# Four graph layers on one core: a relation pass that adds its sums two groups later and by halves, and an edge-MLP pass whose lift and gates move to ScalarE

## The chip, the cores and the metric

The kernel runs on one core of a Trainium2 chip. The metric is the time of one execution in microseconds (us); the median of three runs of the kernel before is 4932.7 us (4929.77 to 4935.26).

The engines are named as in the profile: PE (TensorE, matmuls; PEld its weight loads), DVE (VectorE), ACT (ScalarE), POOL (GpSimd), SP (SyncE, which issues DMAs). A "q" behind a name (DVEq) is the engine's sequencer. SBUF and PSUM are the two on-chip memories; PE writes PSUM only.

## The reference

Four graph layers run one after the other on 6250 nodes of 128 features and 106250 edges sorted by their target node: an attention layer, an edge-MLP layer, a relation layer and a second attention layer, each followed by a residual and a layer norm. The change lies in the third layer and at the end of the second. The third, cut to what matters:

```
xw  = einsum('ni,rio->rno', h, W)                  # 8 relations
msg = xw[rel, src] + bias_term[rel]
gate = sigmoid(sum(msg * gw[rel], -1) + gate_bias[rel])
agg = segment_sum(msg * gate[:, None], dst)        # 6250 nodes
x   = layernorm(x + relu(agg + h @ loop_weight))
```

## The kernel before, in words

**Groups and units.** Edges are cut into 104 groups of 1024 (8 tiles `t` of 128 edges). Each pass runs over the groups; nodes are handled in 13 units of 4 tiles of 128 nodes (the last two of 3 and 2 tiles). Unit `u` is due at group `at`: 9, 18, 26, 35, 43, 52, 60, 69, 77, 86, 94, 100 and 106, so 8.5 groups apart from the first to the eleventh.

**The order.** Each engine has its own program, written by `drive` (or `weave` on ACT): for each step it writes the stages whose lag fits (stage with lag 2 at step n works on group n-2), then the pieces of the units due at this step. Engines meet by semaphores only. Within an engine the order written is the order run.

**The relation pass (`rel_pass`).** POOL gathers eight times 128 rows of `gated_table` for each group into a ring of 8 groups (`gather`, L1327); a row holds 128 features plus one and 8 gates. DVE picks each edge's gate (`gated`, a masked reduce; L1354 to L1363) and writes eight one-hot matrices of 128 edges by 192 keys (24 nodes x 8 relations), weighed by the gate (`one_hot`, L1367). PE multiplies rows by one-hots: eight matmuls that add up to four sums of 128x192, two in each of the PSUM tiles `p_sum[0]` and `p_sum[1]` (`add_up`, L1549). DVE adds the four sums to `net.ring`, a ring of node sums in SBUF, at a position that it loads into a register for each (`add`, `value_load` L1374, L1376). There is one pair of `p_sum` tiles, so PE's group n+1 waits for DVE's adds of group n.

For a unit due at `at`, DVE writes `close` at step at+3 and `residual` at at+4; PE writes at step at+3, behind its `add_up`, the node products (`multiply`, L1570 and L1574, 4 x (1 + 8) matmuls), which `residual` (L1393) waits for. `factors` (L731 to L737) stands at at+5, `evacuate` (L1419) at at+8, behind PE's `tables` of step at+7.

The lags before are `add` 1 and `one_hot` 0, and `add` is written first:

```
drive(sh, [(add, 1), (one_hot, 0)], pieces(True))
```

**The MLP pass (`mlp_pass`)** fills `gated_table` for the relation pass. At the end of each unit ACT normalises (`outer_normalise`, L2007), DVE adds 1 to a copy in `stage` (`lift`, L1911), PE turns it, ACT copies it (`copy_new`, L2014), PE multiplies by the gate weights (`gate_product`, L2120), DVE adds the gate bias (`gate_logits`, L1916), ACT takes a tanh (`bend`, L2019), DVE halves and shifts it (`gates`, L1921), and SP stores the unit.

Of the kernel before, what the change touches and what calls it, by code (L numbers as in the profile page):

```python
# [23 lines left out]
P = 128  # L24
F = 128
# [135 lines left out]
class Net:  # L161


    def __init__(self, nc, ctx, sh, ins, out):
# [23 lines left out]
        self.rel_gate = sb("rel_gate", [P, R])  # L188
        self.rel_gate_bias = sb("rel_gate_bias", [P, R])
        self.fast_base = sb("fast_base", [P, sh.NG])  # L190
# [1057 lines left out]
def rel_pass(net):  # L1248


    nc, sh, a = net.nc, net.sh, net.ins
    names = ["always", "weights_in", "onehot", "masked", "weighed", "summed", "copied", "spread", "added", "closed", "index_in", "pool_passed", "sp_passed", "dve_passed", "act_passed", "pe_passed",
             "x_turned", "xt_ready", "node_product", "variance", "rooted", "factors", "normed", "new_turned", "new_ready", "tab_product",
             "tab_done", "kept", "stored0", "stored1", "bound", "bound_all"]
    with phase(net, names, ["gathered"], RING) as s:
# [66 lines left out]
        @s.block.gpsimd  # L1322
        def _(pool):
            def gather(n):
                wait(pool, s.summed, n - RING + 1)
                for t in given(sh, n):
                    pool.indirect_dma_start(  # L1327
                        out=rows[:, n % RING, t, :], out_offset=None, in_=net.gated_table[:, :],
                        in_offset=bass.IndirectOffsetOnAxis(ap=net.src_i[:, n, t:t + 1], axis=0),
                    ).then_inc(s.gathered[n % RING], 16)  # L1330

            def gather_slow(g):
                pool.wait_ge(s.index_in, (g + 1) * 48)
# [12 lines left out]
            pick(pool, net, fast, slow, net.near)  # L1346
            pool.wait_ge(s.bound, 1)
            nc.gpsimd.partition_all_reduce(most_all[:, :], most[:, :], P, MAX_OVER_PARTITIONS).then_inc(s.bound_all, 1)

        @s.block.vector  # L1350
        def _(dve):
# [7 lines left out]
            def one_hot(n):  # L1359
# [117 lines left out]
            def fast():  # L1477
                drive(sh, [(add, 1), (one_hot, 0)], pieces(True))

# [62 lines left out]
        def _(pe):  # L1542
            def add_up(n):

                pe.wait_ge(s.onehot, n + 1)
                wait(pe, s.added, n)
                for t in range(T):
                    w = t * PAIRS // T
                    end = nc.tensor.matmul(p_sum[w // 2][:, w % 2, 0:KEYS], rows[:, n % RING, t, 0:F], hot[:, n % HALF, t, :],  # L1549
                                           start=(t % (T // PAIRS) == 0), stop=(t % (T // PAIRS) == T // PAIRS - 1))  # L1550
                end.then_inc(s.summed, 1)

# [64 lines left out]
def mlp_pass(net):  # L1617
# [5 lines left out]
             "x_turned", "xt_ready", "node_product", "joined", "inner_rooted", "inner_factored", "inner_normed", "node_scaled", "activated",  # L1623
             "rejoined", "outer_rooted", "outer_factored", "normed", "lifted", "new_turned", "new_copied", "gate_product", "gate_logits", "curved", "tab_done",
             "index_in", "pool_passed", "sp_passed", "dve_passed", "act_passed", "pe_passed"]
    with phase(net, names, ["gathered"], RING, ["operands_in", "hot_in"], HALF, ["stored"], 2) as s:
# [32 lines left out]
        pu = s.ps("pu", [P, UNIT, P])  # L1659
        logit = s.sb("logit", [P, UNIT, R])  # L1660
        curve = s.sb("curve", [P, UNIT, R])
# [39 lines left out]
        def _(sp):  # L1701
# [23 lines left out]
            def load_unit_weights(unit):  # L1725
# [9 lines left out]
                for to, of in [(net.rel_w[:, :, :], a["L2_gnn_W"].rearrange("r i o -> i r o")),  # L1735
                               (rel_b[:, :, :], a["L2_gnn_bias_term"].unsqueeze(0)),
                               (gw, a["L2_gnn_gate_weight"].rearrange("r o q -> (r o q)").partition_broadcast(P).rearrange("p (r o) -> p r o", r=R)),
                               (net.rel_gate_bias[:, :], a["L2_gnn_gate_bias"].rearrange("r q -> (r q)").partition_broadcast(P))]:
                    sp.dma_start(to, of).then_inc(s.rel_in, 16)
# [4 lines left out]

            pieces = [(load_unit_weights, WEIGHTS_FIRST), (store_table, OfTable(4 + HALF))]

# [45 lines left out]
        def _(dve):  # L1792
# [113 lines left out]

            def lift(unit):
                m, k = unit.tiles, unit.u % 2
                dve.wait_ge(s.normed, unit.u + 1)
                wait(dve, s.stored[k], 16 * (unit.u // 2))  # L1910
                nc.vector.tensor_scalar(stage[:, k, 0:m, 0:F], net.x[:, tiles_of(unit), :], 1.0, None, ALU.add).then_inc(s.lifted, 1)  # L1911

            def gate_logits(unit):
                m = unit.tiles
                dve.wait_ge(s.gate_product, unit.u + 1)
                nc.vector.tensor_tensor(logit[:, 0:m, :], p_gate(unit)[:, 0:m, :], over_tiles(net.rel_gate_bias[:, :], m, R), ALU.add).then_inc(s.gate_logits, 1)  # L1916

            def gates(unit):
                m = unit.tiles
                dve.wait_ge(s.curved, unit.u + 1)  # L1920
                nc.vector.tensor_scalar(stage[:, unit.u % 2, 0:m, F:GATED], curve[:, 0:m, :], 0.5, 0.5, ALU.mult, ALU.add)  # L1921
                dve.drain().then_inc(s.tab_done, 1)

            steps = [(copy_w2t, WEIGHTS_FIRST + 2), (lambda unit: lift_weights(unit, 0), WEIGHTS_FIRST + 4), (lambda unit: lift_weights(unit, 1), WEIGHTS_FIRST + 5),
                     (fold_gates, WEIGHTS_FIRST + 6), (join, 6), (inner_factors, 8), (node_affine, 9), (residual, 11), (outer_factors, 13),
                     (lift, NORMED_AT), (gate_logits, OfTable(2)), (gates, OfTable(4))]
            nc.vector.memset(minus[:, :], -1.0)
            nc.vector.memset(eps[:, :], EPS)
            nc.vector.memset(w1e[:, :, :], 0.0)
# [24 lines left out]
        def _(act):  # L1954
# [60 lines left out]

            def bend(unit):

                act.wait_ge(s.gate_logits, unit.u + 1)
                nc.scalar.activation(curve[:, 0:unit.tiles, :], logit[:, 0:unit.tiles, :], ACT.Tanh, scale=0.5).then_inc(s.curved, 1)  # L2019

            def fast():
                weave(sh, [(inner_normalise, 9, True), (outer_normalise, NORMED_AT, True), (lambda unit: copy_new(unit, True), OfTable(1), True), (square, 0, False),
                           (inner_root, 7, True), (outer_root, 12, True), (gelu, 1, False), (node_gelu, 10, True), (bend, OfTable(3), True), (copy_x, 2, True)])

            def slow():
                slow_visits(act, sh, slow_group, None)
                drive_units(sh, [(copy_x, 2), (inner_root, 7), (inner_normalise, 9), (node_gelu, 10), (outer_root, 12), (outer_normalise, NORMED_AT),
                                 (lambda unit: copy_new(unit, False), OfTable(1)), (bend, OfTable(3))])
            pick(act, net, fast, slow)

        @s.block.tensor
        def _(pe):
# [45 lines left out]
            def turn_x(unit, fast):  # L2078
# [5 lines left out]
                else:  # L2084
                    wait(pe, s.joined, unit.u)
                    wait(pe, s.gate_logits, early_up_to(unit.u - 2 if fast else unit.u - 1))
                for t in range(unit.tiles):
# [18 lines left out]
            def turn_new(unit, fast):  # L2106
                pe.wait_ge(s.lifted, unit.u + 1)
                if unit.late:
                    pe.wait_ge(s.pre, 2 * sh.NG)
                    wait(pe, s.gate_logits, unit.u - 1)  # L2110
                else:
# [115 lines left out]
```

## Time and profile before

| | |
|---|---|
| median of three runs | 4932.7 us |
| the profiled execution | 4932.65 us, its span 4930.9 us |
| granted PE clock, mean of the span | 0.719 |
| first attention pass: first window | 0 to 1113 us |
| MLP pass: first gather to the next pass's first | 1122.4 to 2255.9 us |
| relation pass: its first gather to the next pass's first | 2255.9 to 3855.4 us |
| second attention pass | 3855.4 us to the end |

The passes can be told apart by POOL's gathers, which have a line each (L865, L1762, L1327). A row of the timeline gives the start, the length, engine, line, operation, out<-in and count, and in brackets how long the engine had been idle before it, with what ended this. A clock of 1.00 is 2.4 GHz, one of 0.50 is 1.2 GHz; a mean between them is a mix of both.

### The profile page before, as it was taken

The numbers are of one execution on the slowest core, as the hardware profiler recorded it, in microseconds if no ns is written. First come the engines' busy times: TensorE is split into PE (matmuls) and PEld (weight loads), VectorE is DVE, ScalarE is ACT, GpSimd is POOL, SyncE is SP. The second block draws the span as 40 slices with busy tenths as digits, with TensorE's granted clock in tenths as the row PEclk, the third lists the DMA queues.
The fourth block names the chain that finished last, engine by engine and source line by source line (L and its number), as shares of the span: only waits on it lengthen the run. The fifth ranks groups of instructions, "written<-read, shape, count | busy, mean of one in ns | idle before, by whom it ended". The sixth has DMA issues, their size and how long they took to land. (4 is left out here: it accounts for less than half of the span.)

```text
span 4930.9 us, 56065 instructions
## 1 busy us (share of the span) xinstructions
PE 3180.4 (64%) x15914; PEld 2923.8 (59%) x15914; DVE 2866.6 (58%) x6664; ACT 1243.1 (25%) x3270; POOL 3169.7 (64%) x3336
## 2 busy tenths in 40 slices
PE   5777777776888888882444444444445577777776
PEld 4766676665777777772444343434445466666675
DVE  5555555556989999984334444444443456556555
ACT  0011010115888888881000000000000011111111
POOL 5777777766777777746754554554540577777775
PEclk7666666667999999996667676766767666666656
DMA  6555555545555555532211111111110344444442
GB/s 181 168 164 168 172 167 171 166 131 165 174 171 172 173 172 171 174 111 53 56 45 39 41 41 39 40 41 40 39 38 3 101 111 113 113 110 116 111 112 72
DMA packets 283848, 548.18 MB, mean 111 GB/s; under 512 B 108232, under 2 KB 163275, under 8 KB 283516
## 3 DMA queue, kind: packets, MB, share of 16 engines
q0 software_dynamic: 119664, 283.58, 22.6%
q1 hardware_dynamic: 156940, 256.65, 15.9%
q10 hardware_dynamic: 6912, 4.13, 0.3%
q8 instruction: 135, 2.21, 0.2%
q14 instruction: 197, 1.61, 0.1%
HBM read 469.24 MB, written 74.85 MB: 110 GB/s over the span
## 5 line engine op out<-in xcount | busy, mean ns | idle before, releaser
L865 POOL DMA_INDIRECT rows<-gat_table,src_i x1662 | 1570.3, 945 | 521.2 <-issue 518.1
L1327 POOL DMA_INDIRECT rows<-gated_table,src_i x831 | 784.8, 944 | 672.5 <-PE p_sum L1549 418.3
L1549 PE MATMUL p_sum<-hot,rows 128*128 128x192 f32 x1664 | 486.1, 474 | 866.4 <-DVE hot L1367 866.4
L1549 PEld LDWEIGHTS p_sum<-hot,rows 128*128 128x128 f32 x1664 | 456.8, 299 | 891.3 <-DVE hot L1367 891.3
L1762 POOL DMA_INDIRECT rows<-mlp_table,src_i x831 | 791.1, 952 | 289.2 <-issue 288.3
L1170 PE MATMUL p_adc<-adw,hot_t 128*128 128x8 f32 x3328 | 646.5, 332 | 501.0 <-DVE hot_t L905 500.5
L1170 PEld LDWEIGHTS p_adc<-adw,hot_t 128*128 128x128 f32 x3328 | 632.4, 292 | 564.1 <-DVE hot_t L905 562.0
L1178 PE MATMUL p_sum<-rows,hot 128*128 128x133 f32 x3328 | 745.3, 411 | 3.1 <-DVE rows L931 2.9
L1178 PEld LDWEIGHTS p_sum<-rows,hot 128*128 128x128 f32 x3328 | 700.8, 312 | 4.1 <-DVE rows L931 3.9
L1376 DVE TENSOR_TENSOR acc_t<-acc_t,p_sum 128x192 f32 x416 | 147.4, 354 | 767.4 <-PE p_sum L1549 493.2
L2052 PE MATMUL p_sum<-hot,rows 128*128 128x128 f32 x3328 | 449.6, 300 | 174.8 <-ACT rows L1971 174.8
L2052 PEld LDWEIGHTS p_sum<-hot,rows 128*128 128x128 f32 x3328 | 433.7, 214 | 208.7 <-ACT rows L1971 207.7
L911 DVE TENSOR_TENSOR z<-rows,p_adc 128x32 f32<-128x32 f32 x208 | 39.1, 188 | 745.6 <-DMA rows<-gat_table,src_i 723.2
L1110 ACT COPY sums<-p_sum 128x133 f32<-128x133 f32 x208 | 56.5, 272 | 1604.1 <-PE p_sum L1178 1604.1
L2035 PE MATMUL p_pre<-w1e,eat 128*128 128x256 f32 x1664 | 385.5, 385 | 23.6 <-DVEq L1943 21.4
L1961 ACT ACTIVATE junk<-rows 128x256 f32<-128x256 f32 x832 | 335.4, 404 | 120.2 <-DVE rows L1797 113.1
L2035 PEld LDWEIGHTS p_pre<-w1e,eat 128*128 128x128 f32 x1664 | 312.4, 193 | 69.0 <-issue 26.9
L1803 DVE SCALAR_TENSOR_TENSOR rows<-rows,stats,p_affine 128x256 f32<-128x256 f32 x832 | 335.1, 475 | 9.0 <-issue 0.8
L1367 DVE TENSOR_SCALAR hot<-p_keys,key,gate 128x192 f32<-128x192 f32 x832 | 330.1, 469 | 9.2 <-issue 1.2
L1797 DVE TENSOR_TENSOR rows<-rows,p_pre 128x1024 f32<-128x1024 f32 x208 | 247.4, 1217 | 65.6 <-PE p_pre L2035 55.3
L931 DVE TENSOR_TENSOR rows<-rows,p_weight 128x1024 f32<-128x1024 f32 x208 | 253.0, 1216 | 35.9 <-ACT p_weight L1105 35.4
L905 DVE TENSOR_TENSOR hot_t<-drow,p_adc 128x1024 f32<-128x1024 int32 x208 | 253.9, 1221 | 16.0 <-issue 0.4
(288 smaller groups left out, 3545.8 us busy)
## 6 DMA issues: line engine op xcount, KB each, us to landing
drow<-in_dst_rows SPq DMA_DIRECT2D x208, 512.0 KB
hot_table<-hot SPq DMA_DIRECT2D x104, 512.0 KB, 2.9
hot<-hot_table SPq DMA_DIRECT2D x104, 512.0 KB, 4.1
rows<-gat_table,src_i POOLq DMA_INDIRECT x1662
eat<-in_edge_t SPq DMA_DIRECT2D x104, 128.0 KB, 4.2
rows<-mlp_table,src_i POOLq DMA_INDIRECT x831, 2.9
rows<-gated_table,src_i POOLq DMA_INDIRECT x831, 2.5
gat_table<-tab SPq DMA_DIRECT2D x23, 274.0 KB, 3.4
```

The source lines that it names most:

```text
L865: pool.indirect_dma_start(out=rows[:, n % RING, t, :], out_offset=None, in_=net.gat_table[:, :], in_offset=bass.IndirectOffsetOnAxis(ap=ne ...
L905: nc.vector.tensor_tensor(hot_t[:, k, :], drow[:, half, :], p_base.broadcast_to([P, GE]), ALU.is_equal).then_inc(s.turned_onehot, 1)
L1170: end = nc.tensor.matmul(p_adc[k][:, t, 0:2 * H], hot_t[:, k, t * P:(t + 1) * P], adw[:, half, :], start=True, stop=True)
L1178: end = nc.tensor.matmul(p_sum[:, 0:SUMS], hot[:, n % HALF, t, :], rows[:, n % RING, t, 0:SUMS], start=(t == 0), stop=(t == T - 1))
L1327: pool.indirect_dma_start(out=rows[:, n % RING, t, :], out_offset=None, in_=net.gated_table[:, :], in_offset=bass.IndirectOffsetOnAxis(ap= ...
L1367: end = nc.vector.tensor_scalar(hot[:, n % HALF, t, :], p_keys[:, :], key[:, n, t:t + 1], gate[:, n % 2, t:t + 1], ALU.is_equal, ALU.mult)
L1549: end = nc.tensor.matmul(p_sum[w // 2][:, w % 2, 0:KEYS], rows[:, n % RING, t, 0:F], hot[:, n % HALF, t, :], start=(t % (T // PAIRS) == 0) ...
L1762: pool.indirect_dma_start(out=rows[:, n % RING, t, :], out_offset=None, in_=net.mlp_table[:, :], in_offset=bass.IndirectOffsetOnAxis(ap=ne ...
L1803: nc.vector.scalar_tensor_tensor(rows[:, slot, t, :], rows[:, slot, t, :], stats[:, slot, 1, t:t + 1], p_affine[:, 0, :], ALU.mult, ALU.mult)
L1961: nc.scalar.activation(junk[:, t % (T // 2), :], rows[:, slot, t, :], ACT.Square, accum_out=stats[:, slot, 0, t:t + 1])
L2035: end = nc.tensor.matmul(p_pre[half][:, j, :], eat[:, ring, half, :], w1e[:, j, :], start=True, stop=True)
L2052: end = nc.tensor.matmul(p_sum[k][:, b, :], rows[:, n % RING, t, b * F:(b + 1) * F], hot[:, half, t, :], start=(t == 0), stop=(t == T - 1))
```

## The change

In the relation pass DVE writes the one-hots first and the adds with a lag of 2 instead of 1. `add` loads its four positions before it waits, and waits for and releases the sums by halves (`p_sum[0]`, then `p_sum[1]`); PE does the same, so `summed` and `added` count twice for each group.

In the MLP pass `lift` goes to ACT, right behind the normalisation; the gate bias goes into PE's `gate_product` as a second small matmul with a row of ones; the tanh reads PSUM, and ACT writes the gates itself. `gates` stands one step earlier than `bend` did, and the store one step earlier.

```diff
@@ rel_pass, POOL
-                wait(pool, s.summed, n - RING + 1)
+                wait(pool, s.summed, 2 * (n - RING + 1))
@@ rel_pass, DVE
-                wait(dve, s.summed, n - HALF + 1)
+                wait(dve, s.summed, 2 * (n - HALF + 1))
...
             def add(n):
-                dve.wait_ge(s.summed, n + 1)
+                at = [dve.value_load(ring_i[0:1, v:v + 1], min_val=0, max_val=MARGIN - R) for v in range(n * PAIRS, (n + 1) * PAIRS)]
                 for w in range(PAIRS):
-                    v = n * PAIRS + w
-                    first = dve.value_load(ring_i[0:1, v:v + 1], min_val=0, max_val=MARGIN - R)
-                    part = net.ring[:, bass.ds(first, KEYS)]
+                    if w % 2 == 0:
+                        dve.wait_ge(s.summed, 2 * n + w // 2 + 1)
+                    part = net.ring[:, bass.ds(at[w], KEYS)]
                     nc.vector.tensor_tensor(part, part, p_sum[w // 2][:, w % 2, 0:KEYS], ALU.add)
                     end = dve.drain()
-                end.then_inc(s.added, 1)
+                    if w % 2:
+                        end.then_inc(s.added, 1)
...
-                drive(sh, [(add, 1), (one_hot, 0)], pieces(True))
+                drive(sh, [(one_hot, 0), (add, 2)], pieces(True))
@@ rel_pass, PE
-                wait(pe, s.added, n)
...
+                for half in range(2):
+                    if n:
+                        pe.wait_ge(s.added, 2 * (n - 1) + half + 1)
+                    for t in range(half * T // 2, (half + 1) * T // 2):
+                        w, lead_in = divmod(t, T // PAIRS)
+                        end = nc.tensor.matmul(p_sum[half][:, w % 2, 0:KEYS], rows[:, n % RING, t, 0:F], hot[:, n % HALF, t, :],
+                                               start=(lead_in == 0), stop=(lead_in == T // PAIRS - 1))
+                    end.then_inc(s.summed, 1)
@@ mlp_pass, ACT (DVE's lift, gate_logits and gates go)
-                    end = nc.scalar.activation(tile, tile, ACT.Identity, scale=scales[:, k, t:t + 1], bias=shifts[:, k, t:t + 1])
-                end.then_inc(s.normed, 1)
+                    nc.scalar.activation(tile, tile, ACT.Identity, scale=scales[:, k, t:t + 1], bias=shifts[:, k, t:t + 1])
+                act.drain()
+                wait(act, s.stored[k], 16 * (unit.u // 2))
+                nc.scalar.activation(stage[:, k, 0:unit.tiles, 0:F], net.x[:, tiles_of(unit), :], ACT.Identity, bias=one_col[:, 0:1]).then_inc(s.lifted, 1)
...
+            def gates(unit):
+
+                act.wait_ge(s.gate_product, unit.u + 1)
+                nc.scalar.activation(curve[:, 0:unit.tiles, :], p_gate(unit)[:, 0:unit.tiles, :], ACT.Tanh, scale=0.5).then_inc(s.gate_read, 1)
+                act.drain()
+                nc.scalar.activation(stage[:, unit.u % 2, 0:unit.tiles, F:GATED], curve[:, 0:unit.tiles, :], ACT.Identity, scale=0.5, bias=half_col[:, 0:1]).then_inc(s.tab_done, 1)
@@ mlp_pass, PE
-                    end = nc.tensor.matmul(p_gate(unit)[:, i, :], new_of(unit)[:, i, :], net.rel_gate[:, :], start=True, stop=True)
+                    nc.tensor.matmul(p_gate(unit)[:, i, :], new_of(unit)[:, i, :], net.rel_gate[:, :], start=True, stop=False)
+                    end = nc.tensor.matmul(p_gate(unit)[:, i, :], net.ones_row[:, :], gate_b[:, :], start=False, stop=True)
```

DVE's program in the relation pass, before, in the two steps that lead to a unit's `residual` (`mask`, `gate` and `hot` belong to the one-hots; `acc_t` is the ring of sums, `ring_i` the positions; L1393 is `residual`):

```order
L1376 TENSOR_TENSOR acc_t<-acc_t,p_sum_5 128x192
L1374 TENSOR_LOAD ring_i
L1374 ISA x2
L1376 ISA
L1376 TENSOR_TENSOR acc_t<-acc_t,p_sum_5 128x192
L1354 TENSOR_TENSOR mask<-types,p_keys 128x64
L1356 TENSOR_TENSOR mask<-mask,rows 128x64
L1363 TENSOR_REDUCE gate<-mask 128x8
L1367 TENSOR_SCALAR hot<-p_keys,key,gate 128x192 x8
L1393 SCALAR_TENSOR_TENSOR x_nodes<-pu,x_nodes 128x512
L1396 MEMSET acc_t 128x1024 x4
```

The same place on DVE in the change (line numbers are the changed kernel's: L1370 is the load, L1375 the add):

```order
L1366 TENSOR_SCALAR hot<-p_keys,key,gate 128x192 x8
L1370 TENSOR_LOAD ring_i
L1370 ISA x2
L1370 TENSOR_LOAD ring_i
L1370 ISA x2
L1370 TENSOR_LOAD ring_i
L1370 ISA x2
L1370 TENSOR_LOAD ring_i
L1370 ISA x2
L1375 ISA
L1375 TENSOR_TENSOR acc_t<-acc_t,p_sum_5 128x192
L1375 ISA
```

Here the four loads stand in a row behind the one-hots, the adds stand between the one-hots and `residual`, and they are those of two groups earlier.

PE's program for two groups before, with its waits (a semaphore is printed under a name that it had in an earlier pass: `index_in_1` is `onehot`, `w_ready_1` is `added`):

```order
L1549 MATMUL p_sum_5<-hot,rows 128x192 [waits w_ready_1,index_in_1]
L1549 MATMUL p_sum_5<-hot,rows 128x192 x7
L1549 MATMUL p_sum_5<-hot,rows 128x192 [waits w_ready_1,index_in_1]
L1549 MATMUL p_sum_5<-hot,rows 128x192 x7
L1570 MATMUL pu<-lw,xt 128x128 [waits tab_done_1,product_1,base_ready_1]
```

And in the change (`index_in_1` is `onehot`, `inner_folded_1` is `added`):

```order
L1551 MATMUL p_sum_5<-hot,rows 128x192 [waits inner_folded_1,index_in_1]
L1551 MATMUL p_sum_5<-hot,rows 128x192 x3
L1551 MATMUL p_sum_5<-hot,rows 128x192 [waits inner_folded_1]
L1551 MATMUL p_sum_5<-hot,rows 128x192 x3
L1551 MATMUL p_sum_5<-hot,rows 128x192 [waits inner_folded_1,index_in_1]
```

PE's matmuls keep their number and order; the wait for `added` is split, and what it waits for stands a step later in DVE's program, behind the one-hots of the next group.

## Rows read from the trace of the kernel before

**Rows 1.** Busy time by stretch; columns PE, PEld, DVE, ACT, POOL, then PE clock.

```profile
1122.00:2255.00 1133.00, 907.62 (x5596) 815.54 (x5596) 989.07 (x1854) 913.99 (x2261) 802.23 (x834) 0.92 0.53 162
...
2300.00:2450.00 150.00, 60.33 (x214) 57.41 (x214) 58.06 (x167) 1.87 (x2) 113.22 (x120) 0.64 0.24 56
2450.00:3840.00 1390.00, 638.84 (x2498) 615.21 (x2497) 569.68 (x1640) 44.09 (x99) 637.88 (x676) 0.70 0.16 37
```

**Rows 2.** The page's costliest groups, the relation pass's lines.

```profile
L1327 POOL DMA_INDIRECT rows<-gated_table,src_i x831 | 784.8, 944 | 672.5 <-PE p_sum L1549 418.3
L1549 PE MATMUL p_sum<-hot,rows 128*128 128x192 f32 x1664 | 486.1, 474 | 866.4 <-DVE hot L1367 866.4
...
L1376 DVE TENSOR_TENSOR acc_t<-acc_t,p_sum 128x192 f32 x416 | 147.4, 354 | 767.4 <-PE p_sum L1549 493.2
```

**Rows 3.** Timeline of DVE, one regular group of the relation pass.

```profile
3054.37 0.35 DVE L1376 TENSOR_TENSOR acc_t<-acc_t,p_sum 128x192 f32 x1 [5.72 <-PE p_sum L1549]
...
3057.75 0.36 DVE L1376 TENSOR_TENSOR acc_t<-acc_t,p_sum 128x192 f32 x1 [0.77 <-issue]
...
3059.11 3.17 DVE L1367 TENSOR_SCALAR hot<-p_keys,key,gate 128x192 f32<-128x192 f32 x8
3068.02 0.35 DVE L1376 TENSOR_TENSOR acc_t<-acc_t,p_sum 128x192 f32 x1 [5.73 <-PE p_sum L1549]
```

**Rows 4.** Timeline of PE, the same group, and a unit's node products.

```profile
3062.34 4.91 PE L1549 MATMUL p_sum<-hot,rows 128*128 128x192 f32 x16 [8.73 <-DVE hot L1367]
...
3080.74 0.38 PE L1570 MATMUL pu<-lw,xt 128*128 128x128 f32 x2
...
3096.90 1.30 PE L1549 MATMUL p_sum<-hot,rows 128*128 128x192 f32 x7
```

**Rows 5.** Timeline of DVE, a unit's pieces: evacuate, residual to next add, factors.

```profile
3021.33 0.78 DVE L1419 TENSOR_TENSOR tab<-ph,gat_row 128x274 f32<-128x274 f32 x2
...
3097.10 0.69 DVE L1393 SCALAR_TENSOR_TENSOR x_nodes<-pu,x_nodes 128x512 f32<-128x512 f32 x1 [7.50 <-PE pu L1574]
...
3105.18 0.35 DVE L1376 TENSOR_TENSOR acc_t<-acc_t,p_sum 128x192 f32 x1 [0.84 <-issue]
...
3113.71 0.16 DVE L737 SCALAR_TENSOR_TENSOR shift<-work,scale 128x4 f32<-128x4 f32 x1
```

**Rows 6.** Line L1374's instructions, the position loads (ns min/median/max).

```profile
L1374 DVEq TENSOR_LOAD <-ring_i x416: 296/302/316, 2279.5 to 3801.2; - x139
L1374 DVEq FUSED_REGOPS  x416: 183/183/183, 2279.8 to 3801.6; - x139
```

**Rows 7.** Lines L680 (MLP) and L1387, narrow windows: when DVE's sequencer reached them.

```profile
L680 DVEq TENSOR_LOAD <-base_i x1: 301/301/301, 1600.8 to 1600.8; - x1
...
L1387 DVEq DRAIN  x1: 2958/2958/2958, 3073.0 to 3073.0; - x1
```

**Rows 8.** Timeline of DVE at these two moments, what the engine was running.

```profile
1600.41 2.35 DVE L1797 TENSOR_TENSOR rows<-rows,p_pre 128x1024 f32<-128x1024 f32 x2
...
3072.76 3.17 DVE L1367 TENSOR_SCALAR hot<-p_keys,key,gate 128x192 f32<-128x192 f32 x8
```

**Rows 9.** Line L1327, the relation pass's gathers (ns min/median/max).

```profile
L1327 POOL DMA_INDIRECT rows<-gated_table,src_i x831: 938/944/1259, 2255.9 to 3686.0; - x167
...
DMA to landing us min/median/max: 2.4/2.5/4.9
```

**Rows 10.** MLP pass: lines L1797, L1911 and L2014.

```profile
L1797 DVE TENSOR_TENSOR rows<-rows,p_pre x208: 1201/1216/1223, 1141.1 to 2195.0; 128x1024 f32<-128x1024 f32 x104
...
L1911 DVE TENSOR_SCALAR stage<-x_nodes x13: 294/427/2334, 1384.3 to 2246.5; 128x512 f32<-128x512 f32 x11, 128x384 f32<-128x384 f32 x1, 128x256 f32<-128x256 f32 x1
...
L2014 ACT COPY xt<-pu x9: 567/567/568, 1407.6 to 2104.2; 128x512 f32<-128x512 f32 x9
```

**Rows 11.** Timeline, the last group's first DVE instruction and the next pass's first gather.

```profile
3788.83 0.22 DVE L1354 TENSOR_TENSOR mask<-types,p_keys 128x64 f32<-128x64 f32 x1
...
3855.41 0.95 POOL L865 DMA_INDIRECT rows<-gat_table,src_i  x1 [9.46 <-issue]
```

More of the change, by code:

```diff
@@ L1545, in add_up @@
                 pe.wait_ge(s.onehot, n + 1)
-                wait(pe, s.added, n)
[L1547 to L1551, printed above, removed]
+                for half in range(2):
[6 more added lines that the diff above has]
+                    end.then_inc(s.summed, 1)
             def turn_x(unit):
@@ L1659, in mlp_pass @@
         pu = s.ps("pu", [P, UNIT, P])
-        logit = s.sb("logit", [P, UNIT, R])
+        gate_b = s.sb("gate_b", [1, R])
+        half_col = s.sb("half_col", [P, 1])
+        one_col = s.sb("one_col", [P, 1])
         curve = s.sb("curve", [P, UNIT, R])
@@ L1737, in load_unit_weights @@
                                (gw, a["L2_gnn_gate_weight"].rearrange("r o q -> (r o q)").partition_broadcast(P).rearrange("p (r o) -> p r o", r=R)),
-                               (net.rel_gate_bias[:, :], a["L2_gnn_gate_bias"].rearrange("r q -> (r q)").partition_broadcast(P))]:
+                               (gate_b[:, :], a["L2_gnn_gate_bias"].rearrange("r q -> (r q)").unsqueeze(0))]:
                     sp.dma_start(to, of).then_inc(s.rel_in, 16)
@@ L1743, in store_table @@
                 sp.dma_start(table[:, tiles_of(unit), :], stage[:, unit.u % 2, 0:unit.tiles, :]).then_inc(s.stored[unit.u % 2], 16)
-            pieces = [(load_unit_weights, WEIGHTS_FIRST), (store_table, OfTable(4 + HALF))]
+            pieces = [(load_unit_weights, WEIGHTS_FIRST), (store_table, OfTable(3 + HALF))]
             def fast():
@@ L1905, in outer_factors @@
                 dve.drain().then_inc(s.outer_factored, 1)
[L1907 to L1922, printed above, removed]
             steps = [(copy_w2t, WEIGHTS_FIRST + 2), (lambda unit: lift_weights(unit, 0), WEIGHTS_FIRST + 4), (lambda unit: lift_weights(unit, 1), WEIGHTS_FIRST + 5),
-                     (fold_gates, WEIGHTS_FIRST + 6), (join, 6), (inner_factors, 8), (node_affine, 9), (residual, 11), (outer_factors, 13),
-                     (lift, NORMED_AT), (gate_logits, OfTable(2)), (gates, OfTable(4))]
+                     (fold_gates, WEIGHTS_FIRST + 6), (join, 6), (inner_factors, 8), (node_affine, 9), (residual, 11), (outer_factors, 13)]
             nc.vector.memset(minus[:, :], -1.0)
+            nc.vector.memset(one_col[:, :], 1.0)
+            nc.vector.memset(half_col[:, :], 0.5)
             nc.vector.memset(eps[:, :], EPS)
@@ L2014, in copy_new @@
                 nc.scalar.copy(new_of(unit)[:, 0:unit.tiles, :], p_new(unit)[:, 0:unit.tiles, :]).then_inc(s.new_copied, 1)
-            def bend(unit):
-                act.wait_ge(s.gate_logits, unit.u + 1)
-                nc.scalar.activation(curve[:, 0:unit.tiles, :], logit[:, 0:unit.tiles, :], ACT.Tanh, scale=0.5).then_inc(s.curved, 1)
+            def gates(unit):
[3 more added lines that the diff above has]
+                nc.scalar.activation(stage[:, unit.u % 2, 0:unit.tiles, F:GATED], curve[:, 0:unit.tiles, :], ACT.Identity, scale=0.5, bias=half_col[:, 0:1]).then_inc(s.tab_done, 1)
             def fast():
                 weave(sh, [(inner_normalise, 9, True), (outer_normalise, NORMED_AT, True), (lambda unit: copy_new(unit, True), OfTable(1), True), (square, 0, False),
-                           (inner_root, 7, True), (outer_root, 12, True), (gelu, 1, False), (node_gelu, 10, True), (bend, OfTable(3), True), (copy_x, 2, True)])
+                           (inner_root, 7, True), (outer_root, 12, True), (gelu, 1, False), (node_gelu, 10, True), (gates, OfTable(2), True), (copy_x, 2, True)])
             def slow():
@@ L2027, in slow @@
                 drive_units(sh, [(copy_x, 2), (inner_root, 7), (inner_normalise, 9), (node_gelu, 10), (outer_root, 12), (outer_normalise, NORMED_AT),
-                                 (lambda unit: copy_new(unit, False), OfTable(1)), (bend, OfTable(3))])
+                                 (lambda unit: copy_new(unit, False), OfTable(1)), (gates, OfTable(2))])
             pick(act, net, fast, slow)
@@ L2085, in turn_x @@
                     wait(pe, s.joined, unit.u)
-                    wait(pe, s.gate_logits, early_up_to(unit.u - 2 if fast else unit.u - 1))
+                    wait(pe, s.gate_read, early_up_to(unit.u - 2 if fast else unit.u - 1))
                 for t in range(unit.tiles):
@@ L2109, in turn_new @@
                     pe.wait_ge(s.pre, 2 * sh.NG)
-                    wait(pe, s.gate_logits, unit.u - 1)
+                    wait(pe, s.gate_read, unit.u - 1)
                 else:
```

5 lines of the change are left out of this document (2 added, 3 removed).

## The prediction, written before the run

> **What bounds the kernel now.** I read the busy time by stretch first, then the costliest groups, then the timeline of single groups. The kernel is a row of passes, and the change lies nearly all in one of them, so its worth is read there: in the relation pass, from its first gather at 2255.9 us [rows 9] to the next pass's first at 3855.41 [rows 11].
>
> In that pass no engine is busy even half of the time [rows 1]: PE 639 us, VectorE 570 and GpSimd 638 of 1390. The reader should look at who waits for whom [rows 2]: PE was idle 866 us ahead of its matmuls, for VectorE's one-hots; VectorE was idle 767 us ahead of its adds, 493 of them for PE's sums; and GpSimd 672 us, of which 418 for PE's sums, because the ring of gathered groups is full. Two engines work in turn and the third waits for both.
>
> One regular group shows the turn [rows 3, 4]. VectorE's four adds run from 3054.37 to 3058.11 (3.74 us), mask, gate and one-hots until 3062.28 (4.17), and then it waits 5.73 for PE, which takes 4.91 for the group's matmuls. The next group's first add starts at 3068.02: a period of 13.65 us. Gathers alone go faster: before the ring was full, 120 were issued in 150 us [rows 1], 1.25 us each or 10.0 for the eight of a group. So the pass loses at least 3.65 us per group to the turn. The whole way from the first gather to the last group's first instruction is 3788.83 - 2255.9 = 1532.9 us [rows 9, 11], so that the twelve units on it cost (1532.9 - 104 x 13.65)/12 = 9.4 each beside the groups.
>
> **The change, part by part.** *The order.* With lag 2, VectorE writes the one-hots of group n+2 between its adds of n-1 and of n. The adds of n-1 release PE for group n, and PE has the time of these one-hots for its matmuls. By halves it starts when the first two adds are done: then come two more adds (1.05, below) and one-hots (4.17), 5.2 us, against PE's 4.91. So VectorE finds its sums ready, and a regular step is what VectorE does itself.
>
> *That step.* The one-hots stay at 4.17. An add is 0.355 behind an idle stretch of 0.77 [rows 3]; 0.302 + 0.183 of that are the position load and its register work [rows 6], and they leave the gap now. That leaves at most 0.285; the gaps between the load's own instructions go too, so I take 0.17: an add costs 0.525, four 2.1. The step is 6.27 us (6.73 with 0.285).
>
> *The four loads* cost nothing if they run beside the one-hots. The trace of before shows VectorE's sequencer far ahead of its engine: a position load of the MLP pass ran at 1600.8, while the engine was busy with two adds that had begun at 1600.41 and lasted until 1602.8; and the drain that stands behind a group's eight one-hots was reached at 3073.0, 0.24 us after the first of them began, at 3072.76 [rows 7, 8]. Four loads in a row, at about 0.62 each with gaps, take 2.5 us, and the one-hots 3.17. Without this cover they would cost 2.5 per group (first rival). No row shows four in a row, so 0 to 2.5 stays open; I take 0, by those two rows.
>
> *A unit.* `residual` now stands behind the adds of a group whose release PE needs first. PE does a whole `add_up` and then the node products, 3096.90 - 3080.74 = 16.2 us [rows 4]. An `add_up` takes 4.91 at the granted clock of that stretch, and 16/7 of 1.30, that is 3.0, behind node products, at full clock [rows 4]. `residual` therefore waits 3.0 to 4.9 + 16.2 - 1.05 = 18.1 to 20.0 us, against 7.50 before [rows 5]: the stall that is late next. Its own work runs from 3097.10 to 3105.18 - 0.84 = 3104.34, 7.3 with its drain. `evacuate` waits likewise for an `add_up` and four matmuls of the table, which I price like the node products' 36 (16.2/36 = 0.45 each, 1.8): 3.7 to 5.7 us; its work is 1.2 (0.78 and a small copy). `factors`, four instructions of 0.16 with drains, is 1.0 [rows 5]. A unit is 31.3 to 35.2 us; I take the middle, 33.3, since the mean granted clock of 0.70 [rows 1] lies between the two levels and PE will be busier.
>
> *The sum.* A unit cycle is 8.5 groups: VectorE needs 8.5 x 6.27 + 33.3 = 86.6 us, the gathers 85.0. The two are almost level, VectorE slightly longer. Until the first `residual` (step 13) gathers set the pace: group 13 has landed 14 x 10.0 + 2.5 = 142.5 us after the first gather [rows 1, 9]. From there to the last group there are 90 steps and 11 units: 90 x 6.27 + 11 x 33.3 = 931. The last group starts at 1073 us instead of 1532.9: **460 us gained** (482 with the short unit, 398 with the long step and long unit). The tail, 66.6 us before [rows 11], grows by the adds of groups 102 and 103, which now stand on VectorE's way beside the last units: 4 us. Net 456, bounds 394 to 478.
>
> *Gathers, ring and queues.* A gather waits for the sums of eight groups earlier; PE finishes a group about 20 us after its gathers (10.0 for the next group's, 4.17, 1.05 and 4.91), plus a unit's 33, and the ring gives 80, so GpSimd hardly waits. SP only moves the store up by a step, behind gates that are written two steps earlier: nothing.
>
> *The MLP pass.* VectorE loses the lift (0.43 [rows 10]) and two instructions on 128x32, with gaps 1.1 us per unit; ScalarE gets a drain and a 128x512 activation (its copy of that size takes 0.567 [rows 10]), also about 1.1, in front of the squares of the next group, which VectorE's scaling waits for. VectorE is the busier (989 of 1133 us against 914 [rows 1]), and its steps of (2195.0 - 1141.1)/103 = 10.2 us [rows 10] are a little longer than the gathers' 10.0, so its microsecond counts. With nine units in the loop that is -10 if only VectorE counts, +10 if only ScalarE does; I take -3.
>
> Against the profiled execution, 4932.65 us (the median is 4932.7): 4932.65 - 456 - 3 = **4474 us**.
>
> **The rivals.** *The loads are not hidden* (the sequencer starts them only when the one-hots are done): the step is 8.77, 142.5 + 90 x 8.77 + 366 = 1298, the gain 231 and the time 4702. Each half microsecond that sticks out costs 45. Against it stand rows 7 and 8; for it, that eight instructions and four loads in a row are in no row.
>
> *The engines still take turns*: if PE's start on a group is late enough that its 4.91 adds to VectorE's 6.27, the step is 11.2, a unit 26, and the pass 142.5 + 1008 + 286 = 1437, so 4840. Against it: the margin of 0.3 us above, and two PSUM tiles with a release each; for it, that the margin is thin at the low clock.
>
> *The gathers slow down* beside a busier VectorE, the case on the other side. The pass is as long as before if a gather's cadence is 1532.9/831 = 1.84 us, an issue of 1.54 with its gap of 0.30, instead of 0.944; from there on the change loses. The slowest of 831 took 1.26 [rows 9]; all at that rate give 12.5 per group, a pass of 1300 and 4704. Against it: with one-hots beside them the gathers took 0.944 in the median. The Trainium skill (SBUF — State Buffer, "Who interferes with whom") has a rule for this: a `tensor_scalar` or copy out of SBUF can take the port pair that GpSimd needs for writing descriptors, for its whole length. If the one-hots did so, their 3.17 us would come on top of the 10.0 of each group: 104 x 13.2 = 1373, time 4780. By the same section an input in PSUM keeps off that pair, and `p_keys` lies there; the median of 0.944 agrees.
>
> **How the numbers follow.** 0.80 for the forecast with its bounds; 0.08 for loads that stick out, wholly or partly; 0.05 for turns; 0.07 for slower gathers, of which 0.02 reach no change and 0.02 a loss. The forecast's bounds are 4932.65 - 478 - 10 = 4445 and 4932.65 - 394 + 10 = 4549. The range adds 10 below (gathers alone as bound, 104 x 10.0 + 2.5 = 1043) and above it a load that sticks out by a quarter microsecond: 4435 to 4570. A measurement of this kernel can tell about 0.2% (10 us) from no change. Faster 0.96, same 0.02, slower 0.02.
>
> **What would show it.** Right: one-hots follow each other every 6.2 to 6.3 us where gathers are not late; adds 0.52 apart; position loads while one-hots run; `residual` waits 18 to 20 us; GpSimd almost never idle for PE's sums; the last gather some 1040 us after the first. Wrong: idle stretches of a microsecond or more between one-hots and the first add (loads), adds that wait for PE in regular groups (turns), gathers longer than 0.95, or an MLP pass longer by over 10 us.

## The result, and the profile after

The changed kernel takes 4463.7 us (median of 4 runs, 4461.8 to 4465.4) beside 4933.1 for the kernel before on the same chip: a ratio of 0.9049, 95% interval 0.9033 to 0.9065. The prediction was 4474, with 4435 to 4570 as its range.

The busy time by stretch of the changed kernel, the MLP pass and most of the relation pass (columns as in [rows 1]):

```profile
1122.00:2258.00 1136.00, 933.26 (x5694) 840.93 (x5694) 978.70 (x1819) 928.51 (x2288) 797.86 (x834) 0.91 0.52 162
...
2400.00:3330.00 930.00, 573.32 (x2479) 548.71 (x2478) 557.28 (x1617) 41.76 (x90) 677.72 (x718) 0.80 0.25 58
```

Nearly the same matmuls (2479 against 2498) now stand in 930 us instead of 1390. The gathers' lines, with what GpSimd waited for (the first of the MLP pass, the rest of the relation pass):

```profile
L1766 POOL DMA_INDIRECT rows<-mlp_table,src_i x831: 942/947/1133, 1123.8 to 2162.8; - x167
L1326 POOL DMA_INDIRECT rows<-gated_table,src_i x831: 940/944/1359, 2258.3 to 3295.4; - x167
  PE p_sum L1551: 1.8, 6
```

The second attention pass's first gather, on GpSimd's timeline:

```profile
3384.61 0.95 POOL L864 DMA_INDIRECT rows<-gat_table,src_i  x1 [9.47 <-issue]
```

GpSimd waits 1.8 us for PE's sums where it waited 418.3 [rows 2]. The relation pass lasts 3384.61 - 2258.3 = 1126.3 us instead of 1599.5 [rows 9, 11], 473.2 less. The MLP pass lasts 2258.3 - 1123.8 = 1134.5 instead of 1133.5 (2255.9 [rows 9] less 1122.4), and the pass ahead of both 1.4 more. The span falls by 470.9, from 4930.9 to 4460.0.

The timeline of VectorE around the first unit (L1366 one-hots, L1375 adds, L1393 `residual`, L1419 `evacuate`):

```profile
2405.85 0.35 DVE L1375 TENSOR_TENSOR acc_t<-acc_t,p_sum 128x192 f32 x1 [0.15 <-issue]
2426.97 0.69 DVE L1393 SCALAR_TENSOR_TENSOR x_nodes<-pu,x_nodes 128x512 f32<-128x512 f32 x1 [20.77 <-PE pu L1576]
...
2433.99 0.22 DVE L1353 TENSOR_TENSOR mask<-types,p_keys 128x64 f32<-128x64 f32 x1
...
2434.88 3.17 DVE L1366 TENSOR_SCALAR hot<-p_keys,key,gate 128x192 f32<-128x192 f32 x8
...
2447.23 0.22 DVE L1353 TENSOR_TENSOR mask<-types,p_keys 128x64 f32<-128x64 f32 x1
...
2448.12 3.17 DVE L1366 TENSOR_SCALAR hot<-p_keys,key,gate 128x192 f32<-128x192 f32 x8
2451.21 0.34 DVE L1375 TENSOR_TENSOR acc_t<-acc_t,p_sum 128x192 f32 x1
2451.72 0.35 DVE L1375 TENSOR_TENSOR acc_t<-acc_t,p_sum 128x192 f32 x1 [0.16 <-issue]
...
2452.80 0.35 DVE L1375 TENSOR_TENSOR acc_t<-acc_t,p_sum 128x192 f32 x1 [0.16 <-issue]
2453.27 0.22 DVE L1353 TENSOR_TENSOR mask<-types,p_keys 128x64 f32<-128x64 f32 x1
...
2462.23 0.79 DVE L1419 TENSOR_TENSOR tab<-ph,gat_row 128x274 f32<-128x274 f32 x2 [2.90 <-PE ph L1593]
...
2463.23 0.21 DVE L1353 TENSOR_TENSOR mask<-types,p_keys 128x64 f32<-128x64 f32 x1
```

From group to group it was 13.65 us [rows 3]; a step is now 2453.27 - 2447.23 = 6.04. The first add begins as the last one-hot ends, without the 5.73 us of waiting. `residual` has become the long wait.

The position loads of one group (line L1370, 2434 to 2442 us; count, ns min/median/max, first and last start):

```profile
L1370 DVEq TENSOR_LOAD <-ring_i x4: 298/298/308, 2435.1 to 2437.3; - x4
```

These four ran while that group's one-hots did, which begin at 2434.88 and end at 2438.05. What VectorE waited for ahead of the masks, of `residual` and of the adds in the whole pass (idle us, times; in the last row also the longest):

```profile
L1353 DVE TENSOR_TENSOR mask<-types,p_keys x104: 212/221/234, 2273.6 to 3310.2; 128x64 f32<-128x64 f32 x104
...
  DMA rows<-gated_table,src_i: 61.3, 19
...
L1393 DVE SCALAR_TENSOR_TENSOR x_nodes<-pu,x_nodes x13: 424/692/692, 2427.0 to 3361.2; 128x512 f32<-128x512 f32 x11, 128x384 f32<-128x384 f32 x1, 128x256 f32<-128x256 f32 x1
...
  PE pu L1576: 236.5, 13
...
DVE acc_t L1375 <- PE p_sum L1551: 3.0, 2, 2.8
```

VectorE now waits for gathers, 19 times, 13 of them ahead of the first unit. Ahead of its adds, where it waited 493.2 us for PE [rows 2], it waits 3.0, both times in group 102, the last but one.

### The profile page after: what moved, and what is told of

Same layout as the page of the kernel before. It is cut to its first block and busy times, and to the rows that moved or that the text cites. A ratio compares the mean times of both kernels' runs of the same rounds, so it can differ in the third digit from the quotient of the medians.

```text
span 4460.0 us, 56253 instructions
## 1 busy us (share of the span) xinstructions
PE 3146.6 (71%) x16012; PEld 2888.6 (65%) x16012; DVE 2848.8 (64%) x6627; ACT 1257.4 (28%) x3297; POOL 3166.8 (71%) x3336
## 5 line engine op out<-in xcount | busy, mean ns | idle before, releaser
L1551 PE MATMUL p_sum<-hot,rows 128*128 128x192 f32 x1664 | 423.2, 427 | 446.1 <-DVEq L1376 421.5
L1551 PEld LDWEIGHTS p_sum<-hot,rows 128*128 128x128 f32 x1664 | 389.6, 260 | 472.8 <-DVE hot L1366 395.8
L2044 PEld LDWEIGHTS p_sum<-hot,rows 128*128 128x128 f32 x3328 | 438.1, 215 | 191.1 <-ACT rows L1959 189.8
L1366 DVE TENSOR_SCALAR hot<-p_keys,key,gate 128x192 f32<-128x192 f32 x832 | 330.2, 470 | 9.1 <-issue 1.1
L898 DVE TENSOR_TENSOR hot<-reld_all,p_keep 128x1024 f32<-128x1024 f32 x208 | 254.0, 1221 | 2.8 <-DMA adw<-adc_table 1.7
```

The costliest lines, as they stand in the source:

```text
L898: nc.vector.tensor_tensor(hot[:, half, :, :], tiled(net.reld[:, n, :], T, P), over_tiles(p_iota, T, P), ALU.is_equal).then_inc(s.onehot, 1)
L1366: end = nc.vector.tensor_scalar(hot[:, n % HALF, t, :], p_keys[:, :], key[:, n, t:t + 1], gate[:, n % 2, t:t + 1], ALU.is_equal, ALU.mult)
L1551: end = nc.tensor.matmul(p_sum[half][:, w % 2, 0:KEYS], rows[:, n % RING, t, 0:F], hot[:, n % HALF, t, :], start=(lead_in == 0), stop=(lea ...
L2044: end = nc.tensor.matmul(p_sum[k][:, b, :], rows[:, n % RING, t, b * F:(b + 1) * F], hot[:, half, t, :], start=(t == 0), stop=(t == T - 1))
```

## The experiments

Each is a short edit of the changed kernel or of the one before. The kernel before took 4935.3 us (median) beside e1 to e4 and 4938.3 beside e5 to e10, so the changed kernel stands at 4466 and 4469 there by its ratio. e3, e4, e5, e7, e8 and e9 have one run each; the runs of the others spread over 2 to 12 us, so differences of that size mean little in the six.

**e1, e2: each pass alone.** e1 has the changed relation pass and the old MLP pass, e2 the other two. The line that tells the relation passes apart:

```diff
@@ e2: rel_pass as before (e1: mlp_pass as before, with DVE's lift, gate_logits and gates)
-                drive(sh, [(one_hot, 0), (add, 2)], pieces(True))
+                drive(sh, [(add, 1), (one_hot, 0)], pieces(True))
```

> Only the relation pass is changed; the MLP pass is that of before. Theory (the gain is the relation pass's alone): ratio to before 0.905, time 4460 to 4466 us, relation pass (its first gather to the next pass's first) 1126 us as in the changed kernel, MLP pass 1133 us as before. Rival (the MLP part earns a few us, as forecast with -3): 4 us or more above the changed kernel.

> Only the MLP pass is changed. Theory: VectorE's saved microsecond per unit and ScalarE's added one cancel, the pass takes 1132 to 1136 us (before 1133.5, changed kernel 1134.5) and the whole 4930 to 4936 us. Rival (VectorE sets the pace): the pass shorter by about 10 us, 4923. Rival (ScalarE sets it): longer by about 10 us, 4943.

e1 took 4464.2 us, ratio 0.9041 (0.9026 to 0.9056); e2 4938.5, ratio 1.0010 (1.0000 to 1.0019). The whole gain is the relation pass's. The MLP edit costs about 3 us here, at the edge of the interval; its theory allowed for none. Against e1 the changed kernel is about 2 us slower, within the noise.

**e3: sums not released by halves.**

```diff
-                    if w % 2 == 0:
-                        dve.wait_ge(s.summed, 2 * n + w // 2 + 1)
+                    if w == 0:
+                        dve.wait_ge(s.summed, 2 * n + 2)
...
-                    if w % 2:
-                        end.then_inc(s.added, 1)
+                    if w == PAIRS - 1:
+                        end.then_inc(s.added, 2)
```

> The changed kernel, but VectorE waits for all four sums of a group and releases them together. Theory (PE has 5.2 us of VectorE's time with halves, only 4.1 without): in regular steps that are not late by gathers, PE's 2.8 to 4.9 us stick out by up to 0.9 us, the residual waits 1 us longer; a unit cycle of 8.5 groups grows from 84 to 85 to 93 us and passes the gathers' 85; the pass grows by 10 to 80 us, time 4475 to 4540. Rival (order alone matters): within 5 us of 4464.

It took 4511.8 us, about 46 more. A group's first add on VectorE's timeline, and all waits of adds for PE (us, times, longest):

```profile
2573.80 0.35 DVE L1375 TENSOR_TENSOR acc_t<-acc_t,p_sum 128x192 f32 x1 [1.59 <-PE p_sum L1551]
...
DVE acc_t L1375 <- PE p_sum L1551: 41.0, 52, 5.6
```

Without halves PE has only the one-hots' 4.0 us for a group's matmuls, which take 2.8 to 5.5 (last section), and adds wait for it 52 times, 41.0 us in all instead of 3.0: most of the 46. So the halves provide the margin that the prediction called thin. Order and loads without them still gain 423 us of 469.

**e4: the loads back between the adds.**

```diff
-                at = [dve.value_load(ring_i[0:1, v:v + 1], min_val=0, max_val=MARGIN - R) for v in range(n * PAIRS, (n + 1) * PAIRS)]
...
-                    part = net.ring[:, bass.ds(at[w], KEYS)]
+                    v = n * PAIRS + w
+                    first = dve.value_load(ring_i[0:1, v:v + 1], min_val=0, max_val=MARGIN - R)
+                    part = net.ring[:, bass.ds(first, KEYS)]
```

> The changed kernel, but each position is loaded right before its add, as before. Theory (the four loads are hidden behind the one-hots only if they stand ahead of the adds): adds 1.1 us apart instead of 0.5, the step 6.04 + 2.4 = 8.4 us less what the first load hides, 0.6: 7.8 to 8.4; a unit cycle 99 to 104 us against the gathers' 85; last group's one-hots 120 to 190 us later, time 4585 to 4660. Rival (loads cost nothing wherever they stand, or the gathers hide them): within 10 us of 4464.

It took 4609.9 us, some 144 more. A step on VectorE's timeline:

```profile
2495.81 0.22 DVE L1353 TENSOR_TENSOR mask<-types,p_keys 128x64 f32<-128x64 f32 x1
...
2503.79 0.22 DVE L1353 TENSOR_TENSOR mask<-types,p_keys 128x64 f32<-128x64 f32 x1 [0.21 <-issue]
...
2507.79 0.35 DVE L1376 TENSOR_TENSOR acc_t<-acc_t,p_sum 128x192 f32 x1
2508.91 0.35 DVE L1376 TENSOR_TENSOR acc_t<-acc_t,p_sum 128x192 f32 x1 [0.77 <-issue]
2510.09 0.35 DVE L1376 TENSOR_TENSOR acc_t<-acc_t,p_sum 128x192 f32 x1 [0.83 <-issue]
```

The first load is hidden (no idle time ahead of the first add), the other three are not, 0.6 us each: a step of 2503.79 - 2495.81 = 7.98 us, 1.94 more than 6.04. This is the first rival's price made real, less the one load that stays hidden (it had put 2.5).

**e5: the old order, with the change's loads and halves.**

```diff
-                drive(sh, [(one_hot, 0), (add, 2)], pieces(True))
+                drive(sh, [(add, 1), (one_hot, 0)], pieces(True))
```

> The changed kernel with the order of before: adds with lag 1, written ahead of the one-hots; loads together and halves stay. Theory (the order hides PE's time): VectorE waits for PE again behind each group's one-hots; a step is 4.04 of one-hots, 2.4 to 4.9 of PE less what the first half hides, and 2 of adds: 8.5 to 10.3 us, near the gathers' 10.0, and a unit costs 10 to 20 more: time 4480 to 4640, so loads and halves alone give more than half of the gain. Rival (order alone carries the gain): steps of 12 us or more, time over 4750.

It took 4664.6 us, 25 above the upper bound of its theory and far below the rival. One step on VectorE's timeline:

```profile
2506.67 0.35 DVE L1375 TENSOR_TENSOR acc_t<-acc_t,p_sum 128x192 f32 x1 [3.12 <-PE p_sum L1551]
...
2508.78 0.35 DVE L1375 TENSOR_TENSOR acc_t<-acc_t,p_sum 128x192 f32 x1 [1.24 <-PE p_sum L1551]
...
2509.77 0.22 DVE L1353 TENSOR_TENSOR mask<-types,p_keys 128x64 f32<-128x64 f32 x1
...
2520.03 0.22 DVE L1353 TENSOR_TENSOR mask<-types,p_keys 128x64 f32<-128x64 f32 x1
```

The turns are still there, 3.12 + 1.24 us of waiting in steps of about 10.3 (2520.03 - 2509.77 = 10.26) instead of 13.65. So shorter adds and halves alone bring about 274 us, since in a chain of turns every shortened link counts; the order, put on top of them, brings the other 196. What the order brings without them, no run shows.

**e6: one-hots first, the adds one group later.**

```diff
-                drive(sh, [(one_hot, 0), (add, 2)], pieces(True))
+                drive(sh, [(one_hot, 0), (add, 1)], pieces(True))
```

> The changed kernel with one-hots first and the adds with lag 1 instead of 2. Theory (what hides PE is that one-hots stand between two groups' adds, and lag 1 has that too; lag 2 only makes the residual wait for one more group of PE): regular steps as in the changed kernel, the residual waits 13 to 15 us instead of 20.8, evacuate does not wait for PE's sums; VectorE's unit cycle 72 to 76 us, so the gathers' 85 alone set the pace; last group's one-hots 1045 us after the first gather instead of 1052, tail 68 instead of 74: 8 to 16 us faster, time 4448 to 4456. Rival (lag 2 is needed): steps of 8 us or more, time 4500 or more.

It took 4453.3 us, ratio 0.9017 (0.9005 to 0.9029), 16 less than the changed kernel's 4469 there. VectorE's masks, `residual` and the gathers, as above, and then the `add_up` ahead of the first unit's products on PE's timeline, in the changed kernel and in e6:

```profile
L1353 DVE TENSOR_TENSOR mask<-types,p_keys x104: 212/222/223, 2281.0 to 3307.7; 128x64 f32<-128x64 f32 x104
...
  DMA rows<-gated_table,src_i: 190.2, 53
...
  PE pu L1576: 130.5, 13
...
L1326 POOL DMA_INDIRECT rows<-gated_table,src_i x831: 943/947/1028, 2265.1 to 3303.4; - x167
...
2405.31 5.46 PE L1551 MATMUL p_sum<-hot,rows 128*128 128x192 f32 x16 [4.18 <-DVEq L1376]
...
2401.66 5.46 PE L1551 MATMUL p_sum<-hot,rows 128*128 128x192 f32 x16 [3.87 <-DVEq L1376]
```

`residual` waits 10.0 us in the mean instead of 18.2, less than the 13 to 15 of the theory, which took off one group of PE. In both kernels PE does one `add_up` and then the products that `residual` waits for. With a lag of 2 the adds that release this `add_up` stand right ahead of `residual`, so VectorE waits for all of it (2405.31 to `residual` at 2426.97). With a lag of 1 they stand a step earlier, and the `add_up` and the first products run beside that step's wait for gathers, one-hots and adds: in e6 PE starts at 2401.66, VectorE's mask stands at 2406.60, and `residual`, at 2423.40, waits 10.86 us instead of 20.77. VectorE has room, waits for gathers 53 times, and reaches the last group 1042.6 us after the first gather (3307.7 - 2265.1) instead of 1051.9.

**e7: one-hots read the keys from SBUF.**

```diff
-                    end = nc.vector.tensor_scalar(hot[:, n % HALF, t, :], p_keys[:, :], key[:, n, t:t + 1], gate[:, n % 2, t:t + 1], ALU.is_equal, ALU.mult)
+                    end = nc.vector.tensor_scalar(hot[:, n % HALF, t, :], keys[:, :], key[:, n, t:t + 1], gate[:, n % 2, t:t + 1], ALU.is_equal, ALU.mult)
```

> The changed kernel, but the one-hots read their keys from the SBUF tile instead of PSUM. Rival to the forecast (gathers slowed by VectorE's SBUF port, by the rule on the shared pair): one-hots get shorter (0.39 to 0.2 us apart) and a gather that meets them is held up, so that its mean rises from 0.945 to 1.0 to 1.25 us and the pass by 50 to 250 us. Theory that the port does not matter for gathers: 0.945 us each, time within 10 us of 4464.

It took 4471.5 us, within 3 of the changed kernel. The page's rows of its gathers and one-hots, and the one-hots' shortest, median and longest (ns) here and, last, in the changed kernel:

```profile
L1326 POOL DMA_INDIRECT rows<-gated_table,src_i x831 | 787.8, 948 | 282.3 <-issue 281.1
...
L1366 DVE TENSOR_SCALAR hot<-keys,key,gate 128x192 f32<-128x192 f32 x832 | 268.1, 393 | 9.1 <-issue 1.1
...
L1366 DVE TENSOR_SCALAR hot<-keys,key,gate x832: 360/374/614, 2280.7 to 3320.2; 128x192 f32<-128x192 f32 x167
...
L1366 DVE TENSOR_SCALAR hot<-p_keys,key,gate x832: 464/469/479, 2274.4 to 3313.8; 128x192 f32<-128x192 f32 x167
```

A gather took 948 ns in the mean, beside 946 in e6 on the same chip. The Trainium skill (SBUF — State Buffer, "Who interferes with whom") says that a `tensor_scalar` out of SBUF *can* take the port pair that GpSimd needs. These did not hold the gathers up, so the rival of slower gathers fails for keys in SBUF too. It was the one-hots that were held up at times: 162 of the 832 took over 420 ns, and 149 of these began 0.5 to 0.6 us after a gather had begun, while with keys in PSUM all take 464 to 479. So the two do meet, and VectorE waits; what they meet at, no run shows. One-hots became shorter in the mean (393 ns against 471), and the time did not: the gathers set the pace.

**e8, e9: seven gathers instead of eight for each group, with lag 2 and with lag 1.**

```diff
-                for t in given(sh, n):
+                for t in given7(n):
```

> The changed kernel, but every eighth gather of the relation pass is left out (those rows are zero, so the sums lack an eighth of the edges). Gathers then need 8.75 per group, 74.4 us per unit cycle. Theory (gathers at 85 and VectorE's chain at 84 us per unit cycle are level): the pass falls to VectorE's chain and only by 10 to 30 us, time 4435 to 4455, and GpSimd waits for PE's sums. Rival (gathers alone are the bound): it falls by an eighth of 1040, 130 us, to 4334. Rival (VectorE alone): no change.

> Adds one group later instead of two, and every eighth gather of the relation pass left out (its rows are zero, so an eighth of the edges is missing from the result). Theory (with adds two groups later VectorE's chain of about 84 us per unit was level with the gathers' 85, and the residual wait in it falls from 18.2 us (236.5 over 13) to 10.0 (130.5 over 13) with one group): VectorE needs about 51.3 + 10 + 7.2 + 1 + 2 = 72 us per unit, so 728 gathers of 1.25 us set the pace again, 910 us against 1038; the time falls by about 128 us from 4453, to 4325 (4315 to 4350). Rival (the seven gathers gained only 20 us because something else than the adds' place held it, TensorE's chain or the writes of tables): 4425 to 4445, as with two groups.

e8 took 4444.5 us, 24 less than the changed kernel there; e9 4334.0, 119 less than e6. The gathers' line in e8:

```profile
L1331 POOL DMA_INDIRECT rows<-gated_table,src_i x728: 942/947/1173, 2266.0 to 3238.9; - x182
...
  PE p_sum L1557: 66.3, 12
```

And in e9:

```profile
L1331 POOL DMA_INDIRECT rows<-gated_table,src_i x728: 943/947/1034, 2264.0 to 3173.5; - x182
...
  PE p_sum L1557: 3.7, 12
```

The fewer gathers take 909.5 us in e9, 1.25 each, and 972.9 in e8, where GpSimd waits for sums again. In e8 the first eleven units' `residual`s start 83.4 us apart in the mean (2417.14 to 3251.28), in the changed kernel 84.7 (2426.97 to 3274.13). So in the changed kernel VectorE's chain and the gathers are level, and it is the place of the adds that holds VectorE's chain there.

**e10: lag 1, and the MLP pass of before.** The two edits together.

```diff
@@ rel_pass of the change, mlp_pass of before
-                drive(sh, [(one_hot, 0), (add, 2)], pieces(True))
+                drive(sh, [(one_hot, 0), (add, 1)], pieces(True))
```

> The relation pass of the change with its adds one group later instead of two, and the MLP pass of before. Theory (the MLP edit costs 0 to 4 us, the second group of lag costs 8 to 12): 4446 to 4453, a ratio of 0.901 to 0.903 to before, as fast as one group of lag alone or up to 4 us faster. Rival (the two passes hold each other up, so that the MLP edit pays only beside the new relation pass): 4455 to 4465.

It took 4447.1 us, ratio 0.9006 (0.8993 to 0.9018), the fastest here: 6 less than e6 (4445.6 to 4448.1, against 4449.3 to 4454.5). Its two gather lines, MLP pass (code as before) and relation pass:

```profile
L1765 POOL DMA_INDIRECT rows<-mlp_table,src_i x831: 945/949/1385, 1126.5 to 2170.7; - x167
...
L1327 POOL DMA_INDIRECT rows<-gated_table,src_i x831: 943/947/1029, 2257.8 to 3296.1; - x167
```

From the MLP pass's last gather to the relation pass's first it is 87.1 us here and 94.2 to 95.8 in the nine profiles with the MLP edit (95.5 in the changed kernel); with the old MLP pass it was 90.6 before and 91.3 in e1.

## Why the prediction was right, step by step

- **The turn and its end: right, by a safer margin than the one worked out.** A step is what VectorE does itself, and no add of a regular group waits for PE. e5 shows that the turn returns with the old order alone. The prediction wanted a whole group's matmuls, priced at 4.91 us, inside 5.2. Groups at the lower level of the clock (granted clock 0.50 in the one below) took 5.46, more than that. PE, and the first add of the same group:

```profile
2541.09 5.46 PE L1551 MATMUL p_sum<-hot,rows 128*128 128x192 f32 x16 [3.19 <-DVEq L1376]
...
2546.09 0.34 DVE L1375 TENSOR_TENSOR acc_t<-acc_t,p_sum 128x192 f32 x1
```

The matmuls end at 2546.55, 0.46 us behind the first add, and yet no add waits: the first two adds need only the first half of the matmuls.
- **The regular step: 6.27 predicted, 6.04 measured.** The adds start 0.50 to 0.57 us apart, as taken (0.525). But the 4.17 had been read from the end of the fourth add (3058.11 [rows 3]), so the gap behind that add stood in it already and again in the fourth 0.525: the four adds last 2453.15 - 2451.21 = 1.94 instead of 2.1. The rest is that the first add starts at 2451.21, 0.08 before the one-hots' end (2448.12 + 3.17). Together that is 0.23 per step and, over 90 steps, 21 us: the whole difference between the last group's start as predicted, 1073 us after the first gather, and as measured, 3310.2 - 2258.3 = 1051.9.
- **The loads hidden: right.** The first of the group shown starts 0.2 us behind the first one-hot. The cover is no larger than it needs to be: in e7, with shorter one-hots, idle time of 0.1 to 0.9 us stands ahead of nearly every group's first add.
- **A unit: 33.3 predicted, 32.8 measured in the unit shown.** `residual` waited 20.8 us there (18.1 to 20.0 predicted; 17.8 to 20.8, in the mean 19.4, in the eleven units of four tiles) and `evacuate` 2.9 (3.7 to 5.7 predicted). From the end of the adds at 2406.2 to the next mask at 2433.99 it is 27.8; `factors` takes 1.1, and the step with `evacuate` 9.96 - 6.04 = 3.9. Over the pass the term holds as well: from the mask of group 13, at 2400.28, to the last group's it is 909.9 us, and less 90 x 6.04 that leaves 33.3 for each of 11 units, 0.8 of it waits for gathers.
- **Which of the two is longer: wrong by a little.** With 6.04 and the unit shown VectorE needs 8.5 x 6.04 + 32.8 = 84.1 us per unit, the gathers 85.0: GpSimd sets the pace, not VectorE. That they are almost level is right, as e8 shows. At the end, where units stand six groups apart, VectorE falls behind: its last mask starts 14.8 us after the last gather does (3295.4 to 3310.2), in e6 4.3.
- **The tail: +4 predicted, +7.8 measured** (3384.61 - 3310.2 = 74.4 against 66.6 [rows 11]).
- **The MLP pass: -3 predicted, +1 in the profile, about +2 by e1, +3 by e2 and +6 by e6 against e10.** The step that failed counted VectorE's microsecond in the loop. The gathers set the loop's pace with either code (1039.0 us from the first to the last gather in the changed kernel, 1042.9 before, 1044.2 in e10), so what is saved on VectorE there buys nothing, while the stretch behind the last gather grew by 4 to 9. ScalarE's moved work stands in that stretch, in front of a result that VectorE waits for. In the changed kernel (first two rows) and before:

```profile
2226.61 0.72 ACT L1998 ACTIVATE stage<-x_nodes,one_col 128x512 f32<-128x512 f32 x1
...
2229.15 1.25 ACT L1979 ACTIVATE o<-o,shift,scale 128x128 f32<-128x128 f32 x3
...
2226.55 1.25 ACT L1991 ACTIVATE o<-o,shift,scale 128x128 f32<-128x128 f32 x3
```

The normalised `o` starts 2.6 us later, behind the lift and the gates, and VectorE waits 4.6 us for it where it waited for none. In the whole stretch VectorE waits 12.3 us for ScalarE instead of 9.2. The rest of the 4 to 9 is not traced.
- **The rivals.** Loads in the open (e4) and turns (e5) can be had, at less than the prices put on them (4609.9 and 4664.6 us against 4702 and 4840): e4 hides one load of four, and e5's step is 10.3 where 11.2 was put. In e4 the last group starts 3456.0 - 2258.8 = 1197.2 us after the first gather, which with the prediction's sum, 142.5 + 90 x 8.0, leaves 30.4 for each of 11 units, a little under the 32.8 above. Neither happened in the changed kernel, and its gathers took 0.944 us in the median, as before.

Against the profiled execution (4461.8 us) the forecast erred by 12 us: 21 too many in the step, less 4 too few in the tail, 4 in the MLP pass and 1.4 ahead of it. That these cancel in part is luck.

## What to carry to other kernels

When two engines wait for each other in turn, there are two cures: put other work of one engine between its turns, or shorten the links. Here they weigh about the same: taking back the order costs 196 us, the loads 144 and the halves 46. A unit's work that stands in the same two programs paid for the second group of lag: take the smallest lag that ends the turn (here 1, with the one-hots first). Put register loads behind a run of long instructions of the same engine, and look at whether the run is as long as the loads. An edit that unloads an engine brought nothing in a pass that another engine paces, and lengthened its end.

## What the runs showed of the hardware

The clock followed the change by itself: the same work runs at a mean granted clock of 0.80 instead of 0.70 in the relation pass. Two groups on PE's timeline in the changed kernel show the two levels:

```profile
2439.11 5.46 PE L1551 MATMUL p_sum<-hot,rows 128*128 128x192 f32 x16 [12.17 <-DVEq L1376]
2446.21 2.84 PE L1551 MATMUL p_sum<-hot,rows 128*128 128x192 f32 x16 [1.64 <-DVEq L1376]
```

After 12.17 us of idle time the sixteen matmuls took 5.46 us, at a granted clock of 0.50 (2439.11 to 2444.57), and 2.84 after 1.64, at 1.00 (2446.21 to 2449.05): about 2 to 1, the levels of 1.2 and 2.4 GHz. The prediction had allowed for it only in the middle that it took for a unit; the regular step did not need it, since no add waited for PE at either level. In e3, where PE is not covered, it decides: of the 21 groups whose matmuls took under 3 us, one add waited, for 0.3 us, and the rest of the 41.0 us stands ahead of slower groups.

A one-hot of 128x192 took 374 ns in the median (393 in the mean) with its keys in SBUF (e7), and 469 (470 in the mean) with them in PSUM (the changed kernel).
